# Register loads from aligned places, ScalarE's rounds written out, the output base begun early, both row loads of a pair on ScalarE's queue and the result copy on VectorE

**Profiler page.** How to read it: one execution, slowest core, us unless ns; L and a number is a source line. 1 busy time by engine, 2 the same in 40 slices (tenths; PEclk the granted TensorE clock), 3 DMA queues, 4 the chain that set the end, 5 groups by cost and what they waited for, 6 DMA issues and landing times. The chain is left out here.

```text
span 572.8 us, 9863 instructions
## 1 busy us (share of the span) xinstructions
PE 373.1 (65%) x2213; PEld 314.7 (55%) x2214; DVE 292.2 (51%) x1064; ACT 212.3 (37%) x506; POOL 252.3 (44%) x283
## 2 busy tenths in 40 slices
PE   4646447546257575766556365665728999898993
PEld 2535336446257464656556364555506768576782
DVE  6877824534643443554335355365524545646455
ACT  1457023213123235415243242432594454454540
POOL 3177777777777200000275007772017754771000
PEclk9658658757777878867868777677978999999995
DMA  7996675636547464644567265573101111221111
GB/s 215 388 382 216 192 224 157 194 96 192 162 128 215 125 174 116 170 119 124 146 167 201 60 167 155 166 213 107 56 1 52 52 46 29 55 53 32 38 56 37
DMA packets 95239, 78.45 MB, mean 137 GB/s; under 512 B 11714, under 2 KB 85859, under 8 KB 95075
## 3 DMA queue, kind: packets, MB, share of 16 engines
q1 hardware_dynamic: 73186, 54.96, 31.7%
q0 software_dynamic: 8192, 16.79, 10.1%
q10 hardware_dynamic: 13824, 6.30, 4.0%
HBM read 44.39 MB, written 33.62 MB: 136 GB/s over the span
## 5 line engine op out<-in xcount | busy, mean ns | idle before, releaser
L465 POOL DMA_INDIRECT slots<-tt,pos x128 | 125.2, 978 | 59.0 <-issue 37.5
L484 POOL DMA_INDIRECT tt<-ys,back x64 | 61.9, 967 | 177.1 <-issue 146.2
L718 PE MATMUL big<-prob,wx 128*128 128x128 f32 x640 | 117.2, 343 | 12.2 <-issue 8.4
L718 PEld LDWEIGHTS big<-prob,wx 128*128 128x128 f32 x640 | 108.6, 256 | 14.9 <-issue 10.1
L728 PE MATMUL mid<-w_s,probT 128*128 x320 | 70.8, 360 | 69.7 <-DVE probT L1355 68.5
L728 PEld LDWEIGHTS mid<-w_s,probT 128*128 128x128 f32 x320 | 59.4, 261 | 76.7 <-issue 76.1
L1355 DVE SCALAR_TENSOR_TENSOR probT<-prob 128x256 f32<-128x256 f32 x80 | 34.1, 426 | 125.7 <-issue 101.9
L903 ACT ACTIVATE prob<-big,bias_s 128x256 f32<-128x256 f32 x80 | 37.9, 474 | 154.4 <-PE big L707 143.7
L1345 DVE TENSOR_SCALAR prob<-big,b_s 128x128 f32<-128x128 f32 x160 | 55.3, 346 | 55.7 <-PE big L718 54.7
L707 PE MATMUL big<-ident,xg 128*128 128x128 f32 x160 | 42.6, 358 | 57.6 <-DMA xg<-slots 57.3
L484 POOL DMA_INDIRECT fetched_s<-ys,back x64 | 60.8, 950 | 27.8 <-issue 27.5
(11 more groups left out here) (199 smaller groups left out, 446.6 us busy)
## 6 DMA issues: line engine op xcount, KB each, us to landing
wx<-w SPq DMA_DIRECT2D x160, 128.0 KB, 2.5
ys<-fetched_s SPq DMA_DIRECT2D x4, 2560.0 KB
ys<-ye SPq DMA_DIRECT2D x40, 256.0 KB, 2.6
xg<-slots SPq DMA_DIRECT2D x80, 64.0 KB, 2.0
xg<-slots ACTq DMA_DIRECT2D x80, 64.0 KB, 1.8
xs<-x SPq DMA_DIRECT2D x4, 512.0 KB, 5.1
w_s<-w SPq DMA_DIRECT2D x1, 2048.0 KB, 10.0
slots<-tt,pos POOLq DMA_INDIRECT x128, 2.3
```

What stands on the lines that cost most here:

```text
L465: pool.indirect_dma_start(slots, bass.IndirectOffsetOnAxis(pos[:, n:n + 1], 0), tt[:, n // K, :], None).then_inc(scattered[h], 16)
L484: pool.indirect_dma_start(fetched_row(4 * i + j), None, ys, bass.IndirectOffsetOnAxis(back[:, n:n + 1], 0))\
L718: last = pe.matmul(big[:, pair % 2, at:at + P], wx[:, 2 * pair + i, P * w:P * w + P], xgT[:, pair % 2, P * i:P * i + P], start=True, stop= ...
```

**Timings so far.**

| what | us |
|---|---|
| median of 3 runs | 576.71 (573.09 to 579.59) |
| the profiled execution, its own time | 574.6 |
| its span in the trace | 572.8 |
| mean granted TensorE clock | 0.796 of full speed |

**Reference program.**

```python
# x: 4 batches x 1024 tokens x 128; E = 32 experts, K = 4 per token, F = 128
xn = layernorm(x)
x  = x + attention(xn) + ffn(xn)      # ffn(xn) holds xn itself as its residual
# attention: one head of 128; scores where col <= row + 1 are masked with -1e9; softmax; @ wo + bo
# ffn: t = rmsnorm(xn); g = t @ gate_w.T + gate_b; top 4 of 32; w = softmax(top 4)
#      h = swiglu(t @ w1[e] + b1[e])   (min/clip at 7, sigmoid(1.702 * glu))
#      out = sum over the 4 experts of w * (h @ w2[e] + b2[e])
```

**Change tried.**

`plan_row` gets 8 more columns, and its ROW0, ROW1 and NEED parts are stored 2 places further on, so that a round's loads begin at a multiple of 8; VectorE's loads of E0 and E1 begin at `it * NP` rather than one further. ScalarE's loops over rounds (`Fori`) become Python loops. Both row blocks of a pair are issued by ScalarE; SyncE keeps weights and stores. `tile_E` moves from ScalarE to VectorE, two pairs behind `tile_G`. `start_output` moves from behind the loop to ScalarE's normalisation stage, whose order changes with it.

```diff
         def plan_of(column, first, n):
+            first = first + column * P + (NP - ROWS_AHEAD if column >= ROW0 else 0)
...
-    sp.reg_load(row_reg, plan_of(ROW0, it * NP + ROWS_AHEAD, NP))
-    sp.reg_load(need_reg, plan_of(NEED, it * NP + ROWS_AHEAD, NP))
...
-                if rows:
-                    load_rows(sp, half_reg, (q + ROWS_AHEAD) % NP, 0, row_reg[q], need_reg[q])
...
             rows_T(0)
             rms_rows(0)
-            for r in range(1, BATCHES):
-                normalise(r)
-                rows_T(r)
+            normalise(1)
+            rows_T(1)
+            start_output(0)
+            rms_rows(1)
+            normalise(2)
+            rows_T(2)
+            normalise(3)
+            rows_T(3)
             keep_ranks(0)
-            rms_rows(1)
             rms_rows(2)
             rms_rows(3)
             pad_rows_behind(act, E // 2, E)
+            start_output(1)
             keep_ranks(1)
+            start_output(2)
             keep_ranks(2)
+            start_output(3)
             keep_ranks(3)
...
+            def load_rows(pair, row0, row1, need):
+                act.reg_alu(half_reg, need, 1, ALU.max)
+                act.wait_ge(dispatched, half_reg)
+                for u, row in ((2 * pair, row0), (2 * pair + 1, row1)):
+                    act.dma_start(xg[:, u, :], slots_v[bass.ds(act.snap(row, min_val=0, max_val=BLOCKS_END), 1), :, :]
+                                  .rearrange("b p d -> (b p) d")).then_inc(rows_in[pair], 16)
...
-            def pairs(i0, i1):
-                with act.Fori(i0, i1) as it:
-                    act.reg_load(row_reg, plan_of(ROW1, it * NP + ROWS_AHEAD, NP))
-                    act.reg_load(need_reg, plan_of(NEED, it * NP + ROWS_AHEAD, NP))
-                    for q in range(NP):
-                        step(it, q + 1)
-                        load_rows(act, half_reg, (q + ROWS_AHEAD) % NP, 1, row_reg[q], need_reg[q])
+            def pairs(it):
+                n = min(NP, PAIRS - ROWS_AHEAD - it * NP)
+                act.reg_load(row0_reg[0:n], plan_of(ROW0, it * NP + ROWS_AHEAD, n))
+                act.reg_load(row1_reg[0:n], plan_of(ROW1, it * NP + ROWS_AHEAD, n))
+                act.reg_load(need_reg[0:n], plan_of(NEED, it * NP + ROWS_AHEAD, n))
+                for q in range(NP):
+                    step(it, q)
+                    if q < n:
+                        load_rows((q + ROWS_AHEAD) % NP, row0_reg[q], row1_reg[q], need_reg[q])
...
-            for r in range(BATCHES):
-                start_output(r)
...
+            def tile_E(n):
+                pair = n % NP
+                tile_upto(dve, y_ps, n + 1)
+                dve.wait_ge(tiles_done, 2 * n + 2)
+                dve.tensor_copy(ye[:, 2 * pair:2 * pair + 2, :].rearrange("p s n -> p (s n)"), mid[:, n % 2, 0:256])\
+                   .then_inc(y_done, 1)
+
             def pairs(it):
-                n = NP if it + 1 < LOOPS else NP - 1
-                dve.reg_load(e0_reg[0:n], plan_of(E0, it * NP + 1, n))
-                dve.reg_load(e1_reg[0:n], plan_of(E1, it * NP + 1, n))
+                dve.reg_load(e0_reg, plan_of(E0, it * NP, NP))
+                dve.reg_load(e1_reg, plan_of(E1, it * NP, NP))
                 for q in range(NP):
-                    tile_HW(it, q)
-                    if q < n:
-                        tile_G(it, q, 1, e0_reg[q], e1_reg[q])
+                    if it + q > 0:
+                        tile_HW(it, q - 1)
+                    tile_G(it, q, 0, e0_reg[q], e1_reg[q])
+                    if it * NP + q > 1:
+                        tile_E(it * NP + q - 2)
```

More of the change, by code:

```diff
@@ L171, in layer @@
         plan = sb("plan_s", [P, PLAN_COLS])
-        plan_row = sb("plan_row", [1, PLAN_COLS * P], I32)
+        plan_row = sb("plan_row", [1, PLAN_COLS * P + NP], I32)
         level_i = sb("level_i", [P, 1], I32)
@@ L216, in plan_of @@
         def plan_of(column, first, n):
+            first = first + column * P + (NP - ROWS_AHEAD if column >= ROW0 else 0)
             if isinstance(first, int):
-                return plan_row[0:1, column * P + first:column * P + first + n]
-            return plan_row[0:1, bass.ds(first + column * P, n)]
+                return plan_row[0:1, first:first + n]
+            return plan_row[0:1, bass.ds(first, n)]
         E0, E1, ROW0, ROW1, NEED = range(PLAN_COLS)
@@ L301, in layer @@
         slots_v = slots.rearrange("(b p) d -> b p d", p=P)
[L303 to L308, removed]
         @block.sync
@@ L337, in _ @@
             pad_rows_behind(sp, 0, E // 2)
-            sp.wait_ge(plan_back, 2)
+            sp.wait_ge(plan_back, 3)
             sp.sem_inc(tiles_done, U - 4)
@@ L344, in _ @@
             e1_reg = [sp.alloc_register(f"e1_reg{n}") for n in range(NP)]
-            row_reg = [sp.alloc_register(f"row_reg{n}") for n in range(NP)]
-            need_reg = [sp.alloc_register(f"need_reg{n}") for n in range(NP)]
-            half_reg = sp.alloc_register("half_reg")
             def load_weights(q):
@@ L354, in _ @@
             ys_v = ys.rearrange("(t p) d -> p t d", p=P)
-            sp.reg_load(row_reg[0:ROWS_AHEAD], plan_of(ROW0, 0, ROWS_AHEAD))
-            sp.reg_load(need_reg[0:ROWS_AHEAD], plan_of(NEED, 0, ROWS_AHEAD))
-            load_rows(sp, half_reg, 0, 0, row_reg[0], need_reg[0])
             sp.reg_load(e0_reg, plan_of(E0, 0, NP))
@@ L362, in _, with step @@
                 load_weights(q)
-                if 0 < q < ROWS_AHEAD:
-                    load_rows(sp, half_reg, q, 0, row_reg[q], need_reg[q])
             sp.wait_ge(cleared, 16 * 4)
-            def step(it, q, weights, rows):
+            def step(it, q, weights):
                 sp.wait_ge(y_done, it * NP + q + 1 + HS)
@@ L389, in _ @@
                 for q in range(NP):
[L390 to L393, removed]
+                    step(it, q, True)
             for q in range(NP):
-                step(LOOPS - 1, q, False, q + ROWS_AHEAD < NP)
+                step(LOOPS - 1, q, False)
             landed(LOOPS, GROUPS - 1)
@@ L734, in _ @@
             pe.wait_ge(tables_loaded, 16 * NTABLES)
-            pe.wait_ge(plan_back, 2)
+            pe.wait_ge(plan_back, 3)
             def step(it, q):
@@ L782, in _ @@
             act.copy(table_in[:], ones2[:, 0:1])
-            head_start(act, HS, xg_done, sl_done, y_done)
+            head_start(act, HS, xg_done, sl_done)
             act.wait_ge(const_loaded, 16 * NCONST)
@@ L909, in tile_S @@
                 act.activation(sl[:, s, :], hg[:, s, :], ACT.Silu, scale=ALPHA).then_inc(sl_done, 1)
[L911 to L916, removed]
             def step(it, q):
@@ L922, in step @@
                     tile_S(it, q, 1)
-                if in_pairs(it, q, -1):
-                    tile_E(it, q, -1)
-            row_reg = [act.alloc_register(f"act_row{n}") for n in range(NP)]
+            row0_reg = [act.alloc_register(f"act_row0{n}") for n in range(NP)]
+            row1_reg = [act.alloc_register(f"act_row1{n}") for n in range(NP)]
             need_reg = [act.alloc_register(f"act_need{n}") for n in range(NP)]
             half_reg = act.alloc_register("act_half")
-            act.wait_ge(plan_back, 2)
@@ L930, in _ @@
-            act.reg_load(row_reg[0:ROWS_AHEAD], plan_of(ROW1, 0, ROWS_AHEAD))
+            def load_rows(pair, row0, row1, need):
[4 more added lines that the diff above has]
+                                  .rearrange("b p d -> (b p) d")).then_inc(rows_in[pair], 16)
@@ L931, in _ @@
+            act.wait_ge(plan_back, 3)
+            act.reg_load(row0_reg[0:ROWS_AHEAD], plan_of(ROW0, 0, ROWS_AHEAD))
+            act.reg_load(row1_reg[0:ROWS_AHEAD], plan_of(ROW1, 0, ROWS_AHEAD))
             act.reg_load(need_reg[0:ROWS_AHEAD], plan_of(NEED, 0, ROWS_AHEAD))
             for q in range(ROWS_AHEAD):
-                load_rows(act, half_reg, q, 1, row_reg[q], need_reg[q])
-            def pairs(i0, i1):
-                with act.Fori(i0, i1) as it:
-                    act.reg_load(row_reg, plan_of(ROW1, it * NP + ROWS_AHEAD, NP))
-                    act.reg_load(need_reg, plan_of(NEED, it * NP + ROWS_AHEAD, NP))
-                    for q in range(NP):
-                        step(it, q + 1)
-                        load_rows(act, half_reg, (q + ROWS_AHEAD) % NP, 1, row_reg[q], need_reg[q])
@@ L943, in _ @@
-            for q in range(-3, 1):
+                load_rows(q, row0_reg[q], row1_reg[q], need_reg[q])
+            def pairs(it):
[7 more added lines that the diff above has]
+                        load_rows((q + ROWS_AHEAD) % NP, row0_reg[q], row1_reg[q], need_reg[q])
@@ L944, in _ @@
+            for q in range(-3, 0):
                 step(0, q)
-            pairs(0, 4)
+            for it in range(4):
+                pairs(it)
             act.wait_ge(weighing, 2)
@@ L948, in _ @@
             act.activation(lg[:], lg[:], ACT.Exp).then_inc(weighing, 1)
[L949 to L956, removed]
+            for it in range(4, LOOPS):
```

(25 more changed lines are left out.)

**Estimate beforehand.** Waits, no full engine, were taken to bound the experts' loop at 4.2 us a pair. Terms 50 + 20 + 10 + 10 - 15 gave 75 us off, stretched to 87: 490 us, range 455 to 535.

**Effect.** Faster: a run takes 17.8% less time than it did.

The changed kernel takes 474.6 us (median of 4 runs, 471.55 to 476.23) against 577.4 us: a ratio of 0.822, 95% interval 0.816 to 0.829, 103 us less.

What follows compares the result with a forecast made beforehand.

Steps and rivals of the forecast that it cites:

- Row loads: In the experts' loop, TensorE's 57.3 us wait for row loads mostly goes with both blocks on ScalarE: 50 us off.
- The turns: At the turn of a round, shorter stands over register and table loads: 20 us off for ScalarE, 10 for VectorE.
- my sum: Whole kernel: four gains less the copies' cost, 75 us off, taken to 87 because waits feed one another.
- The output base: Between loop and attention, `start_output` holds ScalarE 12.4 us; earlier it runs largely in gaps, 10 us off.
- The copy: In the experts' loop, 80 result copies on VectorE, 29 us of work, half hidden, could add 15 us.
- The way to a slower end: In the experts' loop, ScalarE stalls waiting for scattered halves and holds back Silu: 590 us; 0.04 for slower.

**Why the prediction was right.**

The prediction was 490 us, 455 to 535; measured are 474.6. The main cause of the 103 us is a pair of things in the experts' loop, which fell from 324.8 to 228.3 us: the row loads no longer hang on SyncE, and the turn of a round (its two steps with register and table loads) no longer stands still over them as long. With these two alone in the kernel before, the copy still on ScalarE, the output base still late and the rows loaded seven pairs ahead, the kernel took 475.7 us, a ratio of 0.823 where the whole change has 0.822.

- **Row loads: right, in mechanism and size.** I said that TensorE waits for the row block that SyncE issues behind `y_done`, the store and the weights, 57.3 us in all, and counted 50 us. The wait fell to 11.1 us, and 48 steps inside the rounds (a step is one pair of tiles, from Silu to Silu) lost 44.8 us (3.04 to 2.10 us each). With the first block put back on SyncE in the changed kernel, the wait was 70.7 us, the steps 3.24 us and the time 516.3 us. The runs fit a closed loop: copied result, `y_done`, SyncE, landing, transpose, scale, Silu, next copied result. In the kernel before, moving the loads brought a step to 2.50 us, as about 5 us over two steps of lead give, and a lead of three steps to 2.25 us. Which part of SyncE's way, the wait, the store or the weights, cost most was not separated.
- **The turns: right in kind, too small, and the mis-sized term is VectorE's.** I counted 20 us for ScalarE and 10 for VectorE, whose turns only "may shrink too". In rounds 2 to 9 the steps with ScalarE's loads lost 21.3 us and those with VectorE's 20.5. VectorE's stand over its two loads fell from 3.64 to 1.22 us in the turns read. In the kernel before the two engines stood in neighbouring steps, one behind the other. Aligned loads and written-out rounds alone took 55.1 us off those 16 steps and brought 529.6 us. Put back singly in the changed kernel, unaligned loads cost 9.0 us (483.6) and hardware loops 12.7 (487.3).
- **Together they give more than singly, which I only half foresaw.** Both row loads on ScalarE, seven pairs ahead, gave 3.7% alone (557.6 us), the turns alone 8.5%, both 17.7%. The row loads alone need a third unaligned load in ScalarE's turn, whose stand rose from 4.83 to 7.1 us, and the turns took 21.8 us more; the turns alone leave the wait for rows, which grew to 71.4 us. That waits feed one another was in the text, and is why I went beyond my sum; by how much, no row said.
- **The output base: right on its side, 12 us behind the loop.** With it put back the kernel took 486.8 us. What I left out is the front: the first Silu came 9.9 us later. With the output late it still came at 90.5 us, so the output base is not the main reason. Twelve row issues on ScalarE take 6.59 us ahead of its first work, where six took 3.27. The plan arrived 3.1 us later, behind sixteen routing matmuls that took 3.63 us at a granted clock of 0.50 of full speed, where the kernel before had 1.97 us at 1.00. That is not the change's doing: the kernel before with only the row loads moved had 3.62 us at 0.50 there, the changed kernel with only the copy back on ScalarE 1.97 us at 0.99. And the shift that aligns the loop's loads moves ScalarE's very first ones off a multiple of 8: from its last copy of ranks to its first row issue it took 3.17 us, and 1.78 with the alignment undone.
- **The copy: 15 us against, measured about 5, and not clear of the noise.** With the copy back on ScalarE the kernel took 469.7 us (ratio 0.813, 0.806 to 0.821, against 0.822, 0.816 to 0.829). The move was not needed. That the 10 us counted too many here and the 9.9 us forgotten at the front about cancel is luck.
- **The way to a slower end** (ScalarE stalled on scattered halves) did not come: the changed kernel's steps inside the rounds are about 2 us in the rounds before the last scatter (at 190 us) as well as behind it.

By the Trainium skill, "DMA: Bandwidth & Descriptors", Issuing engines are not separate DMA queues, another issuing engine saves only sequencer time. The trace agrees in that landing did not get shorter (2.0 us on SyncE's queue before, 2.6 after); what was gained is where in an engine's order the issue stands.

What paces a step of 2 us now was not tried. Of the 85.4 us still at the turns, 45.1 lie in the steps with VectorE's loads and side work.

**What to carry to other kernels.**

A DMA that refills a buffer should be issued by an engine whose order reaches it as soon as the buffer is free; behind another engine's store, weights and a wait for the result it can close a loop, and then the loop's length divided by the lead is the pace (here about 5 us over two steps, 2.50 us). Look at the turn of a loop as a stage of its own: align bulk register loads, the first ones ahead of the loop too, look in the trace for table loads that a hardware loop repeats in every turn, and write such a loop out. Where different engines stand in neighbouring steps of a turn, both stands count; to bring them into the same step was not tried by itself. When two waits pace one loop, removing one can leave much of its gain to the other (3.7% and 8.5% singly, 17.7% together): try them together before judging one.

**What the runs showed of the hardware.**

- Bulk register loads of 8 from a row in SBUF, beginning at a place that is no multiple of 8: three kept ScalarE 5.5 us behind its last row issue in written-out rounds and 6.6 to 6.7 us at the head of a hardware loop (6.10 and 7.1 to 7.2 us in the idle column, which holds row issues too), two cost VectorE 3.04 to 3.71 us in the turns read. From a multiple of 8, three kept ScalarE at most 2.5 us behind its last row issue in the turn read, two cost VectorE 1.1 to 1.2 us. Which multiple counts was not tried. The Trainium skill, "Runtime: NRT & Kernel Launch", Instruction fetch mechanics, has about 200 ns a register for register loads, in bulk too; it speaks of loads from HBM. The unaligned loads here, 190 to 300 ns a register, are of that size, the aligned ones are well below.
- A hardware loop on ScalarE cost nothing clear in the three turns without table loads (5.2, 5.1 and 5.5 us against 5.2, 5.0 and 4.7), and about 2.4 us a turn where two tables of 1.28 us were loaded again.
- A stall costs TensorE twice here. At a turn of the changed kernel, behind 4.41 us of idle, four matmuls and 1.69 us more of idle, the granted clock was 0.50 of full speed (1.2 GHz) and eight matmuls took 2.07 us; two pairs later it was 1.00 (2.4 GHz) and they took 1.06 us. The view by windows shows both stretches (length, then busy us of PE, PEld, DVE, ACT and POOL, granted clock, DMA share, GB/s). Over the whole span the mean clock rose from 0.796 to 0.844 with the shorter waits:

```profile
255.90:258.10 2.20, 2.12 (x10) 2.12 (x11) 0.00 (x0) 0.00 (x0) 1.59 (x3) 0.50 0.58 186
...
261.60:262.80 1.20, 1.20 (x12) 1.09 (x11) 1.20 (x6) 0.71 (x2) 0.00 (x0) 1.00 0.94 280
```

- The granted clock of one stretch can differ between executions with the same work ahead of it: the sixteen routing matmuls near 46 us, behind 0.7 us of idle each time, ran at 0.50 in six of the eleven traces (3.62 to 3.63 us) and at 0.99 to 1.00 in five (1.97 us).
